# A two-layer graph network on one core: the test for exact counts, who zeroes the count matrix, where in-degrees are made, and one-hots by ScalarE

## The chip, the cores and the metric

One core of a Trainium2 chip. The metric is the device time of one execution in microseconds (us); of several runs the median is given. The engines are PE (TensorE), DVE (VectorE), ACT (ScalarE), POOL (GpSimd) and SP (SyncE, which here only issues DMAs).

## The reference

There are 1250 nodes with 512 features, and 21250 edges sorted by their destination `dst`. Two SAGE layers come first, then one message-passing layer with a GRU. Cut to what matters here:

```python
def sage_conv(x, src, dst, Wl, bl, Wr):
    summed = segment_sum(x[src], dst)
    cnt = segment_sum(ones, dst)
    return (summed / maximum(cnt, 1)[:, None]) @ Wl.T + bl + x @ Wr.T
h = relu(layernorm(x))
x = x + relu(sage_conv(relu(sage_conv(h, ..., Wl0, bl0, Wr0)), ..., Wl1, bl1, Wr1))
```

The third layer (edges' messages, GRU, batch norm) follows; no instruction of it is touched.

## The kernel before

The nodes are ten tiles of 128 (NT = 10, the last one padded). The kernel doesn't gather for the SAGE layers. It builds the count matrix `AT` (source node by destination node, 10 x 128 rows by 1280 columns, fp32): an entry is the number of edges from that source to that destination. A layer is then `u = h Wl` followed by `AT^T u`, a division by the in-degree, and `h Wr` added.

**Building `AT`.** The edges are 166 whole tiles of 128 (FULL) and a tail of two; ET = 167 counts the tail, for which the last 128 edges are loaded. For each whole tile DVE makes two one-hots in fp16 (`tile_hots`, lines 828 to 833): `hot_b`, 128 x 128, the place of the source within its block, and `hot_k`, 128 x 320, the block and the destination within a 32-wide window. PE multiplies them into `psG` (`count_tile`, L1249); three tiles share one accumulation, which DVE adds into `AT` (`add_counts`, L835 to L846). The one-hots have a ring of RB = 4 buffers; the semaphore `hot_used` counts the tiles that PE has done. The general way (L864) does the tail tile at tile 20.

**What goes between.** The order is written out by hand. DVE's loop over the tiles (L898 to L920) has the layer norm, the tables of edges (`edge_tables`, at tile 10), the splitting of transposed weights and features into a high and a low fp32r part (`lo_part`), and from tile 75 on the low part of `u`. PE's loop (L1277 to L1291) has the transposes (`job`) at odd tiles 35 to 61 and from tile 64 on the product for `u` in steps of three matmuls (`step_u`). ACT makes the high parts (`hi_part`, `u_out`) and the normalised features (`make_h`); in its own order it does first all of the jobs' high parts (L537) and then the ten of `u` (L546).

**The exact test.** `edge_tables` takes the minima and maxima of `dst` for each tile, L801 compares the maximum of a tile with the minimum of the next, L802 with that of the tile 32 further; both over ET tiles. If destinations aren't sorted, or one node's edges might be too many, `tab[80]` becomes 1 and is read as `exact` by DVE and PE (L936, L1329). With `exact` > 0, `u_whole` (L927) adds the high and the low part of `u` to fp32 in ten operations and PE multiplies `AT` by it in fp32 (L1319); the profile shows each such call as two matmul passes. Otherwise PE multiplies `AT_r`, the same bytes read as fp32r, by the high and by the low part (L1324, L1325).

**After the counts.** DVE adds the last counts, makes `column_sums` 0 and 1 (L924), then `u_whole(0)`. In `product_sv` (L1300) PE multiplies by `Wr`, waits for `u_whole`, makes the in-degree of one node tile as a product of the column sums with ones (L1314, layer 0 only), and then the block of L1319. DVE turns the in-degree into a reciprocal (`counts_of`), sums columns two tiles ahead, and adds up the layer's output (`sage_sum`).

**The start.** SP loads the indices; POOL makes constants and zeroes `AT` with one memset (L431); ACT issues the loads of `x` once the indices are there (L484 to L487); DVE converts the indices (L718, L719), reduces them (L720 to L725) and builds tables until the first one-hot.

Of the kernel before, what the change touches and what calls it, by code (L numbers as in the profile page):

```python
# [5 lines left out]
P = 128  # L6
N = 1250
# [3 lines left out]
NT = -(-N // P)  # L11
NP = NT * P
LAST = N - (NT - 1) * P
KC = D // P
ET = -(-E // P)
FULL = E // P
# [28 lines left out]
GA = 3  # L45
# [6 lines left out]
RB = 4  # L52
GENERAL_AT = 20
U_AT = 64
# [3 lines left out]
QB = 3  # L58

# [5 lines left out]
FIRST_H = KC  # L67
# [34 lines left out]
def build_gnn(nc, x, src, dst, edge_attr, Wl0, bl0, Wr0, Wl1, bl1, Wr1, W1, b1, W2, b2, W_ih, W_hh,  # L102
# [9 lines left out]
    with ExitStack() as ctx:  # L112
# [77 lines left out]

        AT_r = Part(at_at, 50 * KB)("AT_r", [P, NT, NP], f32r)
        u_at = sage.at
# [25 lines left out]
        def inside(at, nbytes):  # L218
# [44 lines left out]
        keyA = keyed("keyA", [P, NA * GA], f32)  # L263
        from_w = keyed("from_w", [P, NWA], f32)
        one_b = keyed("one_b", [P, P], f16)
        one_k = keyed("one_k", [P, NT * AW], f16)
# [25 lines left out]
        names = """idx_zero idx_loaded x_loaded const at_zero ends_made rows_made tables ends_bcast  # L292
            tab_ready tab2_ready hot_ready hot_used a_added one_ready one_used one_step one_added one_all
            asum_made cnt_done cnt_out ln_stats ln_sqrt ln_ready
# [34 lines left out]
        def _(sp):  # L329
# [14 lines left out]
            def stage_weights(w):  # L344
                if STAGED.index(w):

                    sp.wait_ge(S["tr_pe"], LAST_JOB[STAGED[STAGED.index(w) - 1]] + 1)
                rows_of = weight_rows[w]
                sp.dma_start(stage[:, :, 0:rows_of.shape[1]], rows_of.rearrange("(b p) k -> p b k", p=P))\
                  .then_inc(S["staged"], 16)  # L350

            sp.wait_ge(S["idx_loaded"], 16 * 8)
            stage_weights("Wl0")
            sp.wait_ge(S["x_loaded"], 32)
# [56 lines left out]
        def _(pool):  # L411
# [18 lines left out]
            pool.memset(ones1[:, :], 1.0).then_inc(S["const"], 1)  # L430
            pool.memset(AT[:, :, :], 0.0).then_inc(S["at_zero"], 1)  # L431
            pool.iota(iota[:, :], pattern=[[1, P]], base=0, channel_multiplier=0,
# [49 lines left out]
        def _(act):  # L482
            act.wait_ge(S["const"], 1)
            act.wait_ge(S["idx_loaded"], 16 * 8)  # L484
            act.dma_start(xt[:, 0:NT - 1, :], x[0:(NT - 1) * P, :].rearrange("(n p) d -> p n d", p=P))\
               .then_inc(S["x_loaded"], 16)
            act.dma_start(xt[0:LAST, NT - 1, :], x[(NT - 1) * P:N, :]).then_inc(S["x_loaded"], 16)  # L487
            def ln_root(k):
# [47 lines left out]
            make_h(1)  # L536
            for name, k in JOBS[FIRST_H:PHASE_A]:  # L537
                hi_part(name, k)
                if name == "h" and k + 2 < NT:
                    make_h(k + 2)  # L540

            def u_out(layer, n):
                act.wait_ge(S["u_done"], layer * NT + n + 1)
                act.activation(u_hi[:, n, :], bank[n % 2], ACT.Copy).then_inc(S["u_out"], 1)

            for n in range(NT):  # L546
                u_out(0, n)

# [159 lines left out]
        def _(dve):  # L708
# [84 lines left out]
            def edge_tables():  # L793
# [4 lines left out]


                link(dve.tensor_copy(line[0:1, 0, :], psT[1][0:1, 0:ET]))  # L800
                dve.tensor_tensor(line[0:1, 1, 0:ET - 1], psT[1][0:1, 256:255 + ET], line[0:1, 0, 1:ET], ALU.subtract)  # L801
                link(dve.tensor_tensor(line[0:1, 2, 0:ET - 32], psT[1][0:1, 256:224 + ET], line[0:1, 0, 32:ET],  # L802
                                       ALU.subtract))
                dve.tensor_reduce(ordered[0:1, 0:1], line[0:1, 1, 0:ET - 1], AX.X, ALU.max)
                link(dve.tensor_reduce(ordered[0:1, 1:2], line[0:1, 2, 0:ET - 32], AX.X, ALU.max))
                link(dve.tensor_scalar(ordered[0:1, 2:3], ordered[0:1, 0:1], 0.0, None, ALU.is_gt))
# [21 lines left out]
            def tile_hots(t):  # L828
                if t >= RB:
                    dve.wait_ge(S["hot_used"], t - RB + 1)  # L830
                dve.tensor_scalar(hot_b[t % RB][:, :], iota16[:, 0:P], placeF[:, t:t + 1], None, ALU.is_equal)  # L831
                dve.tensor_scalar(hot_k[t % RB][:, :], iota16[:, :], keyA[:, t:t + 1], None, ALU.is_equal)\  # L832
                   .then_inc(S["hot_ready"], 1)

            def add_counts(g):  # L835
                base = dve.value_load(tab[0:1, g:g + 1], min_val=0, max_val=A_MAX)
                dve.wait_ge(S["hot_used"], TRIPLE_OF[g][-1] + 1)
                if g:
                    dve.wait_ge(S["a_added"], g)
                else:  # L840
                    dve.wait_ge(S["at_zero"], 1)
                if GA * g + GA + 1 > GENERAL_AT:
                    dve.wait_ge(S["one_all"], 1)
                o = AT[:, :, bass.ds(base, AW)]
                dve.tensor_tensor(o, psG[g % 2].rearrange("p (s d) -> p s d", s=NT), o, ALU.add)\  # L845
                   .then_inc(S["a_added"], 1)  # L846
# [76 lines left out]
            dve.wait_ge(S["a_added"], NA)  # L923
            column_sums(0)  # L924
            column_sums(1)

# [8 lines left out]

            exact = dve.value_load(tab[0:1, 80:81], min_val=0, max_val=1)  # L936
            u_whole(0)
            dve.wait_ge(S["bias_loaded"], 16 * 6)

# [9 lines left out]
            for n in range(NT):  # L949
                if n < KC:  # L950
                    lo_part("Wl1", n)
                counts_of(n)
                if n + 2 < NT:
                    column_sums(n + 2)
                sage_sum(0, n)
                if n:
                    lo_part("g", n - 1)
# [236 lines left out]
        def _(pe):  # L1194
# [54 lines left out]
            def count_tile(t):  # L1249
                g = t // GA  # L1250
                if t % GA == 0 and g >= 2:
                    pe.wait_ge(S["a_added"], g - 1)
                pe.wait_ge(S["hot_ready"], t + 1)
                pe.matmul(psG[g % 2], hot_b[t % RB][:, :], hot_k[t % RB][:, :], start=t == TRIPLE_OF[g][0],  # L1254
                          stop=t == TRIPLE_OF[g][-1]).then_inc(S["hot_used"], 1)
# [44 lines left out]
            def product_sv(layer, n):  # L1300
# [7 lines left out]
                if n == 0:  # L1308
                    pe.wait_ge(S["u_whole"], layer + 1)
                if layer == 0:  # L1310
                    pe.wait_ge(S["asum_made"], n + 1)
                    if n >= 2:
                        pe.wait_ge(S["cnt_out"], n - 1)
                    pe.matmul(bank[n % 2][:, 0:1], asum[n % 2], ones1[:, :], start=True, stop=True)\  # L1314
                      .then_inc(S["cnt_done"], 1)
                o = bank[2 + n % 2]
# [5 lines left out]
                with pe.Else():  # L1322
                    for s in range(NT):
                        pe.matmul(o, AT_r[:, s, n * P:(n + 1) * P], u_hi[:, s, :], start=s == 0, stop=False)  # L1324
                        last = pe.matmul(o, AT_r[:, s, n * P:(n + 1) * P], u_lo[:, s, :],  # L1325
                                         start=False, stop=s == NT - 1)
                    last.then_inc(S["sv_done"], 1)

            exact = pe.value_load(tab[0:1, 80:81], min_val=0, max_val=1)  # L1329
# [212 lines left out]
```

## Time and profile before

| | |
|---|---|
| Median of 3 runs (lowest to highest) | 918.04 us (917.89 to 919.01) |
| The profiled execution | 917.12 us |
| Its span, first to last instruction | 915.2 us |
| Mean granted TensorE clock | 0.98 of full speed |
| PE busy | 823.7 us (90%), 3461 matmuls |
| DVE busy | 586.8 us (64%) |
| ACT busy | 319.7 us (35%) |
| POOL busy | 243.0 us (27%) |

A busy share is a mean over stages with different limits. Matmuls are pipelined, so the duration of one is longer than the distance from one to the next; a rate is read from a run of them in the chain of waits. In the chain "PEq", "DVEq" are the sequencers of an engine, and "issue" is time in which it waited for nothing that the profile shows. Durations below come from the profiled execution.

### The profile page before, as it was taken

The page shows a single profiled execution, that of the slowest core. Times are in us where ns is not written, and L with a number is a line of the kernel's source. Part 1 is how long each engine was busy: PE and PEld are TensorE (multiplying, and loading weights), DVE is VectorE, ACT ScalarE, POOL GpSimd, SP SyncE. Part 2 cuts the span into 40 slices and gives each one's busy share as a digit, 9 for nine tenths or more (in the row PEclk, how much of TensorE's full clock was granted, in tenths as well). Part 3 has the DMA queues.
Part 4 walks back from the last instruction along what each step waited for, and adds up shares of the span by engine and source line. Part 5 has one row for each costly group of instructions (what it writes and reads, how often), then busy time and mean ns, then how long its engine had stood idle before and what let it go on. Part 6 is the DMA issues. An engine that isn't in the chain of part 4 may idle for free.

```text
span 915.2 us, 10438 instructions
## 1 busy us (share of the span) xinstructions
PE 823.7 (90%) x3461; PEld 580.0 (63%) x3461; DVE 586.8 (64%) x1073; ACT 319.7 (35%) x618; POOL 243.0 (27%) x233
## 2 busy tenths in 40 slices
PE   2467886999999799998979999999999989999995
PEld 1134443555568455555857777777777878888884
DVE  6899996444323422234659999999997453232587
ACT  2452110110012000003338888888885241111210
POOL 5000000000000000002447777777760000044453
PEclk9989997999999999999989999999999999999998
DMA  6111000010001002002868888888880201110243
GB/s 201 24 47 46 1 1 1 1 47 1 0 1 58 28 19 69 24 21 92 299 197 258 262 260 247 252 250 243 248 265 28 69 9 46 47 47 1 81 138 124
DMA packets 56581, 92.69 MB, mean 101 GB/s; under 512 B 6132, under 2 KB 27880, under 8 KB 56526
## 3 DMA queue, kind: packets, MB, share of 16 engines
q0 software_dynamic: 13360, 43.79, 15.6%
q1 hardware_dynamic: 37598, 37.82, 13.4%
q10 hardware_dynamic: 5568, 10.36, 3.2%
q8 instruction: 32, 0.52, 0.2%
q14 instruction: 23, 0.19, 0.1%
HBM read 81.53 MB, written 10.42 MB: 100 GB/s over the span
## 4 chain that ended last, share of the span: by engine, by line
PE 67%; issue 14%; DVE 14%; DVEq 3%; DMA 2%; POOL 1%; ACT 0%; SPq 0%; ACTq 0%; POOLq 0%
PE ps L1234 25%; PE ps L1319 11%; PE ps L1373 5%; PE ps L1375 4%; PE ps L1374 4%; PE ps L1386 4%; PE ps L1387 4%; DVE hot_k L832 3%; PE ps L1459 2%; PE ps L1227 2%; DVE hot_b L831 2%; DVE AT L845 2%; PE ps L1362 2%; DVEq L934 2%; DMA p_table<-va 1%
## 5 line engine op out<-in xcount | busy, mean ns | idle before, releaser
L1319 PE MATMUL ps<-u_all,AT 128*128 128x512 f32 x400 | 179.2, 604 | 4.6 <-DVEq L934 4.6
L452 POOL DMA_INDIRECT gathered<-p_table,srcI x167 | 158.0, 946 | 68.5 <-issue 49.4
L1319 PEld LDWEIGHTS ps<-u_all,AT 128*128 128x128 f32 x400 | 76.6, 194 | 93.8 <-issue 93.1
L439 POOL TENSOR_TENSOR xt<-x,h 128x512 f32<-128x512 f32 x10 | 13.1, 1320 | 425.7 <-ACT h L581 425.7
L945 DVE TENSOR_TENSOR va<-ps,bl_b 128x512 f32<-128x512 f32 x20 | 13.8, 692 | 146.8 <-PE ps L1319 146.8
L998 DVE TENSOR_TENSOR ps<-ps,gathered 128x1024 f32<-128x1024 f32 x84 | 101.9, 1214 | 2.3 <-PE ps L1375 2.3
L1006 DVE SCALAR_TENSOR_TENSOR m_lo<-ps,m_hi 128x1024 fp32r<-128x1024 f32 x84 | 100.6, 1198 | 0.0
L601 ACT ACTIVATE m_hi<-ps 128x1024 fp32r<-128x1024 f32 x84 | 85.4, 1017 | 8.2 <-DVE ps L998 6.9
L1254 PE MATMUL ps<-hot_k,hot_b 128*128 128x320 f16 x166 | 50.6, 334 | 30.1 <-DVE hot_k L832 29.3
L1373 PE MATMUL ps<-W1b_hi,eaT_hi 128*128 128x512 f32 x167 | 73.7, 441 | 0.9 <-DVE m_lo L1006 0.7
L1386 PE MATMUL ps<-m_hi,hot 128*128 128x512 f32 x167 | 66.2, 396 | 0.8 <-DVE m_lo L1006 0.8
L1374 PE MATMUL ps<-W1b_lo,eaT_hi 128*128 128x512 f32 x167 | 66.4, 398 | 0.0
L1375 PE MATMUL ps<-W1b_hi,eaT_lo 128*128 128x512 f32 x167 | 66.4, 398 | 0.0
L1387 PE MATMUL ps<-m_lo,hot 128*128 128x512 f32 x167 | 65.9, 395 | 0.0
L1234 PE MATMUL ps<-slotA_hi,hT_hi 128*128 128x512 f32 x152 | 61.1, 402 | 1.0 <-DVE hT_lo L790 1.0
L1234 PE MATMUL ps<-slotA_hi,hT_lo 128*128 128x512 f32 x152 | 59.4, 391 | 0.0
L1234 PE MATMUL ps<-slotA_lo,hT_hi 128*128 128x512 f32 x152 | 59.3, 390 | 0.0
L607 ACT ACTIVATE apart<-iota,dstR 128x128 f32<-128x128 f32 x167 | 57.8, 395 | 1.4
L1254 PEld LDWEIGHTS ps<-hot_k,hot_b 128*128 128x128 f16 x166 | 15.6, 99 | 65.2 <-DVE hot_k L832 36.3
L466 POOL TENSOR_TENSOR ta<-ta,rn 128x512 f32<-128x512 f32 x10 | 12.9, 1294 | 140.9 <-DVE ta L1159 140.9
L1234 PE MATMUL ps<-slotB_hi,hT_hi 128*128 128x512 f32 x120 | 50.3, 419 | 0.0
L555 ACT ACTIVATE ht<-za 128x512 f32<-128x512 f32 x10 | 6.3, 632 | 121.1 <-DVE za L946 121.1
(240 smaller groups left out, 1652.4 us busy)
## 6 DMA issues: line engine op xcount, KB each, us to landing
ea<-in_edge_attr SPq DMA_DIRECT2D x83, 128.0 KB, 4.0
stage<-in_L_gnn_W_hh SPq DMA_DIRECT2D x3, 1024.0 KB, 5.3
stage<-in_L_gnn_W_ih SPq DMA_DIRECT2D x3, 1024.0 KB, 5.4
gathered<-p_table,srcI POOLq DMA_INDIRECT x167, 4.1
h_stash<-h ACTq DMA_DIRECT2D x10, 256.0 KB, 4.6
p_table<-va ACTq DMA_DIRECT2D x10, 256.0 KB, 3.5
xh_stash<-xt SPq DMA_DIRECT2D x10, 256.0 KB, 8.9
te<-h_stash SPq DMA_DIRECT2D x10, 256.0 KB, 2.9
```

The source lines that it names most:

```text
L452: pool.indirect_dma_start(out=gathered[b][:, j * D:(j + 1) * D], out_offset=None, in_=p_table[:, :], in_offset=bass.IndirectOffsetOnAxis(a ...
L601: act.activation(m_hi[n % MB][:, 0:w], psQ[n % QB][:, 0:w], ACT.Relu).then_inc(S["m_hi"], 1)
L998: dve.tensor_tensor(psQ[n % QB][:, 0:k], psQ[n % QB][:, 0:k], gathered[n % GB][:, 0:k], ALU.add)\
L1006: dve.scalar_tensor_tensor(m_lo[n % MB][:, 0:w], psQ[n % QB][:, 0:w], 0.0, m_hi[n % MB][:, 0:w].bitcast(f32), ALU.max, ALU.subtract).then_ ...
L1234: last = pe.matmul(o, lhs[a](kc), rhs[b](kc), start=start and kc == 0 and p == 0, stop=stop and kc == KC - 1 and p == 2)
L1254: pe.matmul(psG[g % 2], hot_b[t % RB][:, :], hot_k[t % RB][:, :], start=t == TRIPLE_OF[g][0], stop=t == TRIPLE_OF[g][-1]).then_inc(S["hot_ ...
L1319: last = pe.matmul(o, AT[:, s, n * P:(n + 1) * P], u_all[:, s, :], start=s == 0, stop=s == NT - 1)
L1373: pe.matmul(o, hi[:, e], W1b_hi[:, :], start=True, stop=False)
L1374: pe.matmul(o, hi[:, e], W1b_lo[:, :], start=False, stop=False)
L1375: last = pe.matmul(o, lo[:, e], W1b_hi[:, :], start=False, stop=True)
L1386: pe.matmul(psR, h, m_hi[n % MB][:, j * D:(j + 1) * D], start=i == 0 and j == 0, stop=False)
L1387: last = pe.matmul(psR, h, m_lo[n % MB][:, j * D:(j + 1) * D], start=False, stop=i == PAIRS_OF[g] - 1 and j == tiles_of(n) - 1)
```

## The change

- **The test**: L801 to L805 compare whole tiles only (FULL, not ET), and 31 tiles further, not 32.
- **Zeroing**: POOL's memset is taken away; ACT writes the ten slices of `AT` as fp32r, a copy of a broadcast element with scale 0, as soon as the first constants are there. The first add waits for ten increments of `at_zero`. The two loads of `x` go from ACT's queue to SP's, ahead of Wl0.
- **In-degrees behind**: the column sum of node tile 0 comes after `u_whole(0)`, and each further one after `sage_sum` of the tile before; PE makes the in-degree product after the block, not ahead of it. `AT_r` is gone, `AT` is read as fp32r in its place.
- **One-hots by ACT**: for tiles 43, 46, ... 163 (41 of them) ACT makes `hot_b` with two instructions (the distance from the place, then 1 minus it, cut at 0), two turns ahead of the tile; PE waits for it. ACT's orders for jobs and for `u` become one loop over the tiles.

```diff
+def by_act(t):
+    return t >= 42 and t % GA == 1
...
-        AT_r = Part(at_at, 50 * KB)("AT_r", [P, NT, NP], f32r)
...
+        far = keyed("far", [P, P], f16)
...
             sp.wait_ge(S["idx_loaded"], 16 * 8)
+            sp.wait_ge(S["const"], 1)
+            sp.dma_start(xt[:, 0:NT - 1, :], x[0:(NT - 1) * P, :].rearrange("(n p) d -> p n d", p=P))\
+              .then_inc(S["x_loaded"], 16)
+            sp.dma_start(xt[0:LAST, NT - 1, :], x[(NT - 1) * P:N, :]).then_inc(S["x_loaded"], 16)
             stage_weights("Wl0")
...
-            pool.memset(AT[:, :, :], 0.0).then_inc(S["at_zero"], 1)
...
-            act.wait_ge(S["idx_loaded"], 16 * 8)
-            act.dma_start(xt[:, 0:NT - 1, :], x[0:(NT - 1) * P, :].rearrange("(n p) d -> p n d", p=P))\
-               .then_inc(S["x_loaded"], 16)
-            act.dma_start(xt[0:LAST, NT - 1, :], x[(NT - 1) * P:N, :]).then_inc(S["x_loaded"], 16)
+            for s in range(NT):
+                act.activation(AT[:, s, :].bitcast(f32r), ident[:, 1:2].to_broadcast([P, NP]), ACT.Copy, scale=0.0)\
+                   .then_inc(S["at_zero"], 1)
...
-            for name, k in JOBS[FIRST_H:PHASE_A]:
-                hi_part(name, k)
-                if name == "h" and k + 2 < NT:
-                    make_h(k + 2)
...
-            for n in range(NT):
-                u_out(0, n)
+            def place_hot(t):
+                i = (t - 42) // GA
+                if i:
+                    act.wait_ge(S["hot_b_ready"], i)
+                act.activation(far[:, :], iota16[:, 0:P], ACT.Abs, bias=placeF[:, t:t + 1], scale=-1.0)\
+                   .then_inc(S["hot_b_far"], 1)
+                act.wait_ge(S["hot_b_far"], i + 1)
+                act.wait_ge(S["hot_used"], t - RB + 1)
+                act.activation(hot_b[t % RB][:, :], far[:, :], ACT.Relu, bias=1.0, scale=-1.0)\
+                   .then_inc(S["hot_b_ready"], 1)
+
+            for t in range(35, FULL):
+                if 35 <= t < 35 + 2 * (PHASE_A - FIRST_H) and t % 2:
+                    name, k = JOBS[FIRST_H + (t - 35) // 2]
+                    hi_part(name, k)
+                    if name == "h" and k + 2 < NT:
+                        make_h(k + 2)
+                if t >= U_AT + 7 and (t - U_AT - 7) % NT == 0 and (t - U_AT - 7) // NT < NT:
+                    u_out(0, (t - U_AT - 7) // NT)
+                if t + 2 < FULL and by_act(t + 2):
+                    place_hot(t + 2)
...
-                dve.tensor_tensor(line[0:1, 1, 0:ET - 1], psT[1][0:1, 256:255 + ET], line[0:1, 0, 1:ET], ALU.subtract)
-                link(dve.tensor_tensor(line[0:1, 2, 0:ET - 32], psT[1][0:1, 256:224 + ET], line[0:1, 0, 32:ET],
+                dve.tensor_tensor(line[0:1, 1, 0:FULL - 1], psT[1][0:1, 256:255 + FULL], line[0:1, 0, 1:FULL],
+                                  ALU.subtract)
+                link(dve.tensor_tensor(line[0:1, 2, 0:FULL - 31], psT[1][0:1, 256:225 + FULL], line[0:1, 0, 31:FULL],
                                        ALU.subtract))
...
-                dve.tensor_scalar(hot_b[t % RB][:, :], iota16[:, 0:P], placeF[:, t:t + 1], None, ALU.is_equal)
+                if not by_act(t):
+                    dve.tensor_scalar(hot_b[t % RB][:, :], iota16[:, 0:P], placeF[:, t:t + 1], None, ALU.is_equal)
...
-                    dve.wait_ge(S["at_zero"], 1)
+                    dve.wait_ge(S["at_zero"], NT)
...
-            column_sums(0)
-            column_sums(1)
+
+            exact = dve.value_load(tab[0:1, 80:81], min_val=0, max_val=1)
...
-            exact = dve.value_load(tab[0:1, 80:81], min_val=0, max_val=1)
             u_whole(0)
+            column_sums(0)
...
                 counts_of(n)
-                if n + 2 < NT:
-                    column_sums(n + 2)
                 sage_sum(0, n)
+                if n + 1 < NT:
+                    column_sums(n + 1)
...
                 pe.wait_ge(S["hot_ready"], t + 1)
+                if by_act(t):
+                    pe.wait_ge(S["hot_b_ready"], (t - 42) // GA + 1)
...
-                if layer == 0:
-                    pe.wait_ge(S["asum_made"], n + 1)
-                    if n >= 2:
-                        pe.wait_ge(S["cnt_out"], n - 1)
-                    pe.matmul(bank[n % 2][:, 0:1], asum[n % 2], ones1[:, :], start=True, stop=True)\
-                      .then_inc(S["cnt_done"], 1)
...
-                        pe.matmul(o, AT_r[:, s, n * P:(n + 1) * P], u_hi[:, s, :], start=s == 0, stop=False)
-                        last = pe.matmul(o, AT_r[:, s, n * P:(n + 1) * P], u_lo[:, s, :],
+                        pe.matmul(o, AT[:, s, n * P:(n + 1) * P].bitcast(f32r), u_hi[:, s, :], start=s == 0, stop=False)
+                        last = pe.matmul(o, AT[:, s, n * P:(n + 1) * P].bitcast(f32r), u_lo[:, s, :],
                                          start=False, stop=s == NT - 1)
                     last.then_inc(S["sv_done"], 1)
+                if layer == 0:
+                    pe.wait_ge(S["asum_made"], n + 1)
+                    if n >= 2:
+                        pe.wait_ge(S["cnt_out"], n - 1)
+                    pe.matmul(bank[n % 2][:, 0:1], asum[n % 2], ones1[:, :], start=True, stop=True)\
+                      .then_inc(S["cnt_done"], 1)
```

## Rows read from the trace of the kernel before

**Rows 1.** Table by stage: from:to, length, busy (count) of PE, PEld, DVE, ACT, POOL; clock, DMA.

```profile
77.30:136.00 58.70, 50.56 (x223) 27.06 (x223) 58.49 (x248) 5.97 (x10) 0.00 (x0) 1.00 0.00 1
136.00:148.60 12.60, 3.81 (x18) 3.01 (x19) 11.97 (x15) 0.60 (x1) 0.00 (x0) 0.74 0.00 0
148.60:272.00 123.40, 123.40 (x395) 68.90 (x396) 44.95 (x71) 12.39 (x23) 0.00 (x0) 0.99 0.03 9
```

**Rows 2.** Chain of waits, 138 to 306 us: start, length, what.

```profile
138.51 9.60 DVEq L934
148.75 10.49 PE ps L1319 x20
...
223.41 8.69 PE ps L1319 x20
...
281.84 16.39 PE ps L1234 x72
...
300.40 5.46 DVEq L934
```

**Rows 3.** Timeline of the first 24 us: start, length, engine, line, operation.

```profile
1.82 0.52 POOL L425 MEMSET xt<- 128x512 f32 x1
...
2.79 10.75 POOL L431 MEMSET AT<- 128x12800 f32 x1
...
5.58 8.04 DVE L718 CAST real_f<-real_i 39x128 f32<-39x128 int32 x1 [5.58 <-DMA real_i<-in_dst]
...
5.73 8.03 DVE L719 CAST dst_f<-dst_i 128x256 f32<-128x256 int32 x1
...
7.15 1.28 ACT L511 ACT_TABLE_LOAD   x1 [7.15 <-issue]
...
13.79 0.28 DVE L720 TENSOR_REDUCE ends<-dst_f 128x1 f32<-128x128 f32 x1
...
15.30 0.28 DVE L731 CAST src_f<-src_i 128x256 f32<-128x256 int32 x1
...
23.87 0.49 DVE L845 TENSOR_TENSOR AT<-ps,AT 128x320 f32 x1 [0.20 <-PE ps L1254]
```

**Rows 4.** Timeline, the layer norm's squares on ACT and their first user on DVE.

```profile
31.43 0.71 ACT L519 ACTIVATE va<-xt,sums 128x512 f32<-128x512 f32 x1
...
46.67 0.17 DVE L908 TENSOR_SCALAR mv<-sums 128x10 f32<-128x10 f32 x1
```

**Rows 5.** Timeline of ACT near 700 us: six fp32r copies, four of 1024 columns, two of 512.

```profile
699.82 4.95 ACT L667 ACTIVATE RT_hi<-Racc 128x1024 fp32r<-128x1024 f32 x6 [1.58 <-DVE Racc L1018]
```

**Rows 6.** Timeline at the two changes of stage, before the first blocks of L1319.

```profile
137.42 4.64 DVE L849 TENSOR_REDUCE stage<-AT 128x128 f32<-128x1280 f32 x2
...
139.30 0.39 PE L1234 MATMUL ps<-slotB_hi,hT_lo 128*128 128x512 f32 x1
...
301.00 0.39 PE L1234 MATMUL ps<-slotB_hi,hT_lo 128*128 128x512 f32 x1
```

**Rows 7.** Timeline of DVE in the counting stage; the distance between starts is the cost.

```profile
58.06 0.48 DVE L845 TENSOR_TENSOR AT<-ps,AT 128x320 f32 x1
58.46 0.68 DVE L790 TENSOR_TENSOR hT_lo<-ps,hT_hi 128x512 fp32r<-128x512 f32 x1
59.06 0.24 DVE L831 TENSOR_SCALAR hot_b<-iota,placeF 128x128 f16<-128x128 f16 x1
59.22 0.30 DVE L832 TENSOR_SCALAR hot_k<-iota,keyA 128x320 f16<-128x320 f16 x1
59.44 0.25 DVE L831 TENSOR_SCALAR hot_b<-iota,placeF 128x128 f16<-128x128 f16 x1
```

**Rows 8.** The same stretch, a job on PE and ACT behind it; then L607's group, by line.

```profile
58.22 0.63 PE L1227 MATMUL ps<-ident,ht 128*128 128x128 f32 x4
...
58.88 0.60 ACT L504 ACTIVATE hT_hi<-ps 128x512 fp32r<-128x512 f32 x1 [0.32 <-PE ps L1227]
59.37 0.81 ACT L527 ACTIVATE ht<-xt,shift,rstd 128x512 f32<-128x512 f32 x1
...
L607 ACT ACTIVATE apart<-iota,dstR 128x128 f32<-128x128 f32 x167 | 57.8, 395 | 1.4
```

More of the change, by code:

```diff
@@ L292, in build_gnn @@
         names = """idx_zero idx_loaded x_loaded const at_zero ends_made rows_made tables ends_bcast
-            tab_ready tab2_ready hot_ready hot_used a_added one_ready one_used one_step one_added one_all
+            tab_ready tab2_ready hot_ready hot_used a_added hot_b_ready hot_b_far one_ready one_used one_step one_added one_all
             asum_made cnt_done cnt_out ln_stats ln_sqrt ln_ready
@@ L800, in edge_tables @@
                 link(dve.tensor_copy(line[0:1, 0, :], psT[1][0:1, 0:ET]))
-                dve.tensor_tensor(line[0:1, 1, 0:ET - 1], psT[1][0:1, 256:255 + ET], line[0:1, 0, 1:ET], ALU.subtract)
-                link(dve.tensor_tensor(line[0:1, 2, 0:ET - 32], psT[1][0:1, 256:224 + ET], line[0:1, 0, 32:ET],
+                dve.tensor_tensor(line[0:1, 1, 0:FULL - 1], psT[1][0:1, 256:255 + FULL], line[0:1, 0, 1:FULL],
+                                  ALU.subtract)
+                link(dve.tensor_tensor(line[0:1, 2, 0:FULL - 31], psT[1][0:1, 256:225 + FULL], line[0:1, 0, 31:FULL],
                                        ALU.subtract))
-                dve.tensor_reduce(ordered[0:1, 0:1], line[0:1, 1, 0:ET - 1], AX.X, ALU.max)
-                link(dve.tensor_reduce(ordered[0:1, 1:2], line[0:1, 2, 0:ET - 32], AX.X, ALU.max))
+                dve.tensor_reduce(ordered[0:1, 0:1], line[0:1, 1, 0:FULL - 1], AX.X, ALU.max)
+                link(dve.tensor_reduce(ordered[0:1, 1:2], line[0:1, 2, 0:FULL - 31], AX.X, ALU.max))
                 link(dve.tensor_scalar(ordered[0:1, 2:3], ordered[0:1, 0:1], 0.0, None, ALU.is_gt))
```

## The prediction

> **What bounds the kernel now.** I began with the table by stage, to see which engine never rests in which stretch. While the counts are built (77 to 136 us) DVE is busy 58.49 of 58.70 us, so DVE sets the pace there; from 148.6 to 272 us PE is busy the whole 123.40 us; between them lies a stretch of 12.6 us with PE nearly idle and DVE busy [rows 1]. The chain of waits then says what those stretches consist of. In each of the two SAGE layers ten blocks of 20 passes of line 1319 stand on it, one for each node tile: 8.69 us each, but 10.49 us for the first of a layer, which comes after an idle stretch; behind a plain `product` the same engine does 72 matmuls of 512 columns in 16.39 us, 0.228 us each, against 0.434 for a pass of a block. Ahead of each first block there is a wait for line 934, 9.60 and 5.46 us, which is DVE adding `u_hi` and `u_lo` [rows 2]. Last I read the first 24 us in order of time: DVE's two casts begin at 5.6 us and both end at 13.6 to 13.8, just as POOL's memset of `AT` ends; the same kind of cast takes 0.28 us at 15.30 [rows 3]. Three things are therefore on the path that the change touches: the casts, line 1319 with what it waits for, and DVE's work per tile of edges.
>
> **Part 1, the test.** Tile 166 of the minimum row is not a tile of its own: it is the last 128 edges over again, all but two of them edges of tile 165. With sorted destinations the maximum of tile 165 exceeds that minimum (by 7 for the reference's destinations; no other pair of neighbours exceeds), so the old test says "not sorted" and `exact` is 1. The trace agrees: line 1319 ran, lines 1324 and 1325 did not. Over the 166 whole tiles nothing is positive, and no node spans 31 tiles, so `exact` becomes 0 and the other branch runs for the first time. It does 20 calls for each node tile, `AT` against `u_hi` and `u_lo`, as fp32r. No row shows this very pair; the nearest is line 1234, of the same types and shape with a load of its own for each call, at 0.228 us. A block then costs 20 x 0.228 = 4.55 us. The lower bound is the same (nothing of 512 columns runs faster here), the upper one two passes per call, which is a rival below.
> - 18 blocks: 18 x (8.69 - 4.55) = 74.5 us, all on PE and on the path.
> - Two first blocks: 2 x (10.49 - 4.55) = 11.9 us. Of that 2 x 1.8 is the lower clock: 0.74 was granted between 136 and 148.6 us, a mix of the levels 1.2 and 2.4 GHz, after PE had stood idle [rows 1]. With the wait gone, PE has no such idle stretch there.
> - The additions of line 932 fall away, and the two column sums ahead of them (4.64 us) are moved behind. PE ends its first product at 139.30 + 0.23 = 139.53 us [rows 6], and the first block began at 148.75: 9.2 us. DVE needs only a register load and a drain after its last add, which ends at 137.4; PE's product is what is late next.
> - In layer 1 the product ends at 301.23 [rows 6] and the wait at 305.86 [rows 2]: 4.6 us.
>
> **Part 2, in-degrees behind.** Costed at nothing beyond the column sums named above. A sum takes 4.64 / 2 = 2.32 us [rows 6] and PE now wants it after a product and a block, 2.73 + 4.55 = 7.3 us. If that cover were gone, up to 2.3 us for each node tile would show. For the last node tile three tiny DVE operations come between the block and the transposes of `g`; the next product (2.73 us) covers them. I allow 0 to 1 us.
>
> **Part 3, zeroing by ACT.** The second cast would end at 5.73 + 0.28 = 6.01 us and line 720 start at 6.04 in place of 13.79: 7.75 us, carried by everything behind it on DVE. The next thing that could be late is the zero itself, which the first add wants at 23.87 - 7.75 = 16.12. ACT may start when line 425 ends (2.34), perhaps after its table load (1.28), so by 3.62 [rows 3]. Nearest price: line 667 writes 5120 fp32r columns in six instructions in 4.95 us [rows 5], so 12,800 columns in ten take at most 4.95 x 2.5 = 12.4, end 16.0. No stall by 0.1 us. Below, a gain of the whole 7.75; above, 2 us of it lost should a slice take longer. ACT's stores could hold DVE as POOL's did; but DVE's `hot` operations keep their 0.16 and 0.22 us spacing while ACT runs [rows 7, 8]. The two x loads move from ACT's queue to SP's, ahead of Wl0 and behind the index loads. The users: ACT's squares, the last of which start at 31.43, for a DVE instruction at 46.67 [rows 4], now about 38.9. Cover 6.8 us; were x later by more than that, DVE would wait. Wl0 is wanted at tile 22, more than 10 us after it can land. POOL's remaining constants come 10.7 us earlier and nobody waits for them.
>
> **Part 4, the place one-hot by ACT.** 41 tiles (43, 46, ... 163). DVE saves the spacing of one `hot_b`, 0.16 us [rows 7], 41 x 0.16 = 6.6 us if DVE keeps setting the pace: ten tiles of 0.38, 3.3 adds of 0.40 and one split of 0.60 make 5.7 us, and it would be 5.2. Against this: PE waits for ACT, and behind that wait stand its count, its jobs and its steps of `u`; ACT waits in order too. Tiles 43, 49, 55 and 61 follow a `hi_part` on ACT in the same turn of its loop. From a job's start ACT takes 0.66 to begin, 0.60 for `hi_part`, and at most 2 x 0.395 for Abs and Relu: 2.05 us [rows 8] until PE may count, where DVE needs 2 x 0.38 + 0.40 + 0.60 - 0.16 = 1.6. That is 0.45 late, four times, and 0.8 more at tile 49 behind a `make_h` (line 527's length, [rows 8]): 2.6 us. From tile 64 on only `u_out` stands before the one-hot, at tiles 73, 103, 133, 163: up to 0.60 + 0.79 = 1.4 each, 5.6 if nothing of it is absorbed by the ring of four buffers. So between 6.6 saved and 8.2 lost; DVE's saving and ACT's delays nearly cancel, and I take 0.
> The Trainium skill ("ScalarE: Activation LUTs", Rules for kernel authors) speaks against this part: it would leave relu and simple elementwise work to VectorE. The rows agree as to the price of one instruction, 0.395 against 0.16 to 0.25 us. By the rule each of the 41 tiles is dearer; by the rows it is so only where PE waits for it.
>
> **Sum.** 74.5 + 11.9 + 9.2 + 4.6 + 7.75 + 0 = 108.0 us. The profiled execution took 917.12 us (span 915.2); it becomes 809.1. The median of the runs is 918.04, 0.92 above, so I forecast 810.0.
>
> **The rivals.**
> - *The one-hot on ACT decides.* Each of the 41 tiles costs 2 x 0.395 in place of 0.16 on the path: 41 x 0.63 = 26 us, 836. For it: both instructions are longer than DVE's, and ACT has the conversions as well. Against: the Abs needs nothing but `placeF`, the Relu can go as soon as the tile four back is counted, and ACT is idle nine tenths of 77 to 136 us (5.97 of 58.70 [rows 1]). 0.05.
> - *The start gains little.* Slices take twice as long as line 667 says, the zero ends near 28, and the first add waits 12 us: 822. Or DVE's casts wait behind ACT's stores and the 7.75 stay: 818. The Trainium skill ("SBUF — State Buffer", SBUF: two separate sides) says that VectorE and GpSimd share a port pair under a lock and that ACT has ports of its own; by that, only the first form is possible, and the casts in [rows 3] agree with its first half. 0.04.
> - *The test still says 1.* Then only the start, the column sums and nothing else: 918 - 7.75 - 4.6 = 906. 0.01.
> - *Slower.* The fp32r call on a tile that holds fp32 takes two passes of 0.434 as line 1319's do, so each of 200 calls of a layer costs 0.87: a block is 17.4 us, 20 blocks 20 x 8.7 = 173 us more, less 21.6 for waits and start: 1070. It decides from 0.49 us for one call, where 20 blocks of 9.8 eat up the 21.6 as well. For it: this branch has never run in the trace. Against: line 1234's operands are fp32r tiles that ACT and DVE wrote, and each call there is one pass. 0.02.
>
> **How the numbers follow.** The forecast has 0.87, and 0.01 is left for a time within 0.2% of before (about what a measurement of this kernel can tell from no change). Its range: 810 - 6.6 - 1 = 802; up, 8.2 for part 4, 1 for part 2 and part of the 2 for the start, 820, which also takes in the case of casts that still wait. Faster by over 0.2%: 0.87 + 0.05 + 0.04 + 0.01 = 0.97; slower 0.02.
>
> **What would show it.** Line 718's cast under 1 us and line 720 near 6 us; line 1324/1325 with 400 matmuls spaced 0.228 and line 1319 gone; no wait for line 934 on the chain; the first block of each layer as long as the others; `at_zero` not among DVE's waits; from 43 on PE waiting for `hot_b` by ACT at tiles 49 and 73 and hardly elsewhere. The prediction is wrong if blocks are longer than 5 us, if PE pauses at the new in-degree product, or if the stretch from tile 43 to the last add changes by more than 8 us.

## The result, and the profile after

The changed kernel takes **820.54 us** (median of four runs, 820.14 to 820.88), the kernel before 918.13 beside it: a ratio of 0.8935, 95% interval 0.892 to 0.8951. The forecast was 810.0 with a range of 802 to 820; the direction was right, and the time lies 10.5 us above the forecast, just outside the range. The profiled execution took 820.88 us (span 819.1), against a sum of 809.1. Beside the first four experiments two of seven executions of the kernel before ran slowly (986.23 and 1095.48 us); they are left out of everything below.

The first view is the timeline of the first 16 us: start, length, engine, line, operation.

```profile
0.74 1.28 ACT L494 ACT_TABLE_LOAD   x1 [0.74 <-PEq L1556]
...
2.37 11.70 ACT L494 ACTIVATE AT<-ident 128x1280 fp32r<-128x1280 f32 x10 [0.35 <-POOL xt L435]
...
5.42 0.22 DVE L741 CAST real_f<-real_i 39x128 f32<-39x128 int32 x1 [5.42 <-DMA real_i<-in_dst]
5.56 0.28 DVE L742 CAST dst_f<-dst_i 128x256 f32<-128x256 int32 x1
...
5.87 0.29 DVE L743 TENSOR_REDUCE ends<-dst_f 128x1 f32<-128x128 f32 x1
...
15.95 0.49 DVE L871 TENSOR_TENSOR AT<-ps,AT 128x320 f32 x1 [0.20 <-PE ps L1282]
```

The casts take 0.22 and 0.28 us where they took 8.04 and 8.03 [rows 3], and the first reduction starts at 5.87 in place of 13.79: 7.92 us, forecast 7.75. ACT loaded its table while it waited for POOL, and its ten slices end at 14.07, before the first add wants them; that add waits only for PE, as before [rows 3]. It starts 7.92 us earlier than it did.

The chain of waits from the last tile of edges to the second product, and two lines of groups by line (busy time, mean ns of one):

```profile
135.40 0.40 ACT far L554
...
135.82 0.32 ACT hot_b L558
...
136.28 0.57 PE ps L1282 x3
...
137.84 2.74 PE ps L1260 x12
140.58 0.23 PE ps L1346
140.80 0.23 PE ps L1347
...
145.11 0.12 PE ps L1354 x2
...
145.72 2.76 PE ps L1260 x12
```

```profile
L1347 PE MATMUL ps<-u_lo,AT 128*128 128x512 f32 x200 | 77.9, 389 | 0.0
L1346 PE MATMUL ps<-u_hi,AT 128*128 128x512 f32 x200 | 77.9, 389 | 0.0
```

`exact` is 0: lines 1346 and 1347 ran 200 times each, and the line of the old blocks (1319 of before) has no counterpart in the trace. A block goes from 140.58 to 145.11, 20 calls in 4.53 us, 0.23 apart (an instruction's length of 389 ns overlaps the next; its distance is the cost). It stands directly behind the product: the wait for line 934 [rows 2] is gone, and the in-degree product (line 1354) takes 0.12 us and waits for nothing. In layer 1 the chain shows the same:

```profile
248.12 2.74 PE ps L1260 x12
250.86 0.23 PE ps L1346
```

The first chain shows the surprise: it enters the first product through ACT's one-hot, and the first block starts at 140.58, 8.2 us earlier than before [rows 2], where 7.75 + 9.2 = 16.95 were forecast. All that the start had gained is lost again before that point. The table by stage (from:to, length, then busy time and count of PE, PEld, DVE, ACT, POOL; granted clock, DMA share, GB/s) shows where:

```profile
47.00:75.20 28.20, 18.00 (x86) 12.20 (x87) 23.09 (x77) 18.64 (x39) 0.00 (x0) 0.68 0.17 62
75.20:136.80 61.60, 50.61 (x222) 28.73 (x222) 54.19 (x213) 28.21 (x76) 0.00 (x0) 0.95 0.00 1
140.58:217.10 76.52, 76.52 (x373) 64.28 (x373) 46.11 (x67) 11.04 (x20) 0.00 (x0) 1.00 0.05 15
```

DVE, which in before was busy 58.49 of 58.70 us here [rows 1], now rests 7.4 of 61.60 us and 5.1 of 28.20. It doesn't set the pace any more. In the first of these stretches TensorE was granted 0.68 of its clock, so a mix of 1.2 and 2.4 GHz. The waits of PE from 47 to 75.2 us and then from 75.2 to 137 us (us in total, times, longest; one at 75.19, of 0.88, is in both):

```profile
PE ps L1282 <- ACT hot_b L558: 7.1, 6, 1.8
...
PE ps L1282 <- ACT hot_b L558: 9.1, 8, 1.3
```

One of the later ones, in order of time, and the list of all matmuls after 80 us that waited for ACT:

```profile
81.73 0.31 PE L1282 MATMUL ps<-hot_k,hot_b 128*128 128x320 f16 x1
...
81.92 0.60 ACT L548 ACTIVATE u_hi<-ps 128x512 fp32r<-128x512 f32 x1 [4.06 <-PE ps L1299]
...
82.42 0.39 ACT L554 ACTIVATE far<-iota,placeF 128x128 f16<-128x128 f16 x1
...
82.84 0.31 ACT L558 ACTIVATE hot_b<-far 128x128 f16<-128x128 f16 x1
...
83.29 0.43 PE L1282 MATMUL ps<-hot_k,hot_b 128*128 128x320 f16 x2 [1.26 <-ACT hot_b L558]
...
94.91 0.30 PE L1282 MATMUL ps<-hot_k,hot_b 128*128 128x320 f16 x1 [1.05 <-ACT hot_b L558]
...
101.03 0.43 PE L1282 MATMUL ps<-hot_k,hot_b 128*128 128x320 f16 x2 [1.26 <-ACT hot_b L558]
...
112.54 0.30 PE L1282 MATMUL ps<-hot_k,hot_b 128*128 128x320 f16 x1 [1.07 <-ACT hot_b L558]
...
118.67 0.43 PE L1282 MATMUL ps<-hot_k,hot_b 128*128 128x320 f16 x2 [1.26 <-ACT hot_b L558]
...
130.17 0.30 PE L1282 MATMUL ps<-hot_k,hot_b 128*128 128x320 f16 x1 [1.05 <-ACT hot_b L558]
...
136.28 0.57 PE L1282 MATMUL ps<-hot_k,hot_b 128*128 128x320 f16 x3 [1.25 <-ACT hot_b L558]
```

ACT had been idle for 4.06 us when `u_out` came, and could have made the place one-hot of tile 73 in that time; but in its program that one-hot stands behind `u_out`. So it ran 0.60, 0.39 and 0.31 us in a row while PE stood. The seven waits belong to tiles 73, 94, 103, 124, 133, 154 and 163: for 73, 103, 133 and 163 both stand in one turn of ACT's loop, for 94, 124 and 154 `u_out` is the last thing that ACT does in the turn before.

### The profile page after: what moved, and what is told of

Read it like the earlier page. It is cut to its first block, busy times and chain, and to the rows that moved or that the text cites. A ratio compares the mean times of both kernels' runs of the same rounds, so it can differ in the third digit from the quotient of the medians.

```text
span 819.1 us, 10531 instructions
## 1 busy us (share of the span) xinstructions
PE 744.4 (91%) x3461; PEld 583.9 (71%) x3461; DVE 562.1 (69%) x1012; ACT 358.3 (44%) x710; POOL 232.5 (28%) x232
## 4 chain that ended last, share of the span: by engine, by line
PE 72%; issue 12%; DVE 11%; ACT 2%; DMA 2%; DVEq 1%; POOL 1%; SPq 0%; ACTq 0%; POOLq 0%
PE ps L1260 27%; PE ps L1401 5%; PE ps L1403 5%; PE ps L1402 5%; PE ps L1414 5%; PE ps L1415 5%; PE ps L1347 3%; PE ps L1346 3%; PE ps L1253 3%; PE ps L1487 3%; PE ps L1299 3%; PE ps L1282 2%; PE ps L1390 2%; DVE AT L871 1%; DVE hot_k L858 1%
## 5 line engine op out<-in xcount | busy, mean ns | idle before, releaser
L1347 PE MATMUL ps<-u_lo,AT 128*128 128x512 f32 x200 | 77.9, 389 | 0.0
L1346 PE MATMUL ps<-u_hi,AT 128*128 128x512 f32 x200 | 77.9, 389 | 0.0
L1260 PE MATMUL ps<-slotB_hi,hT_hi 128*128 128x512 f32 x120 | 48.2, 402 | 0.0
L1260 PE MATMUL ps<-slotB_hi,hT_lo 128*128 128x512 f32 x120 | 46.8, 390 | 0.0
L1260 PE MATMUL ps<-slotB_lo,hT_hi 128*128 128x512 f32 x120 | 46.8, 390 | 0.0
```

Source lines behind the costliest of these rows:

```text
L1260: last = pe.matmul(o, lhs[a](kc), rhs[b](kc), start=start and kc == 0 and p == 0, stop=stop and kc == KC - 1 and p == 2)
L1346: pe.matmul(o, AT[:, s, n * P:(n + 1) * P].bitcast(f32r), u_hi[:, s, :], start=s == 0, stop=False)
L1347: last = pe.matmul(o, AT[:, s, n * P:(n + 1) * P].bitcast(f32r), u_lo[:, s, :], start=False, stop=s == NT - 1)
```

## The experiments

The kernel before took 921.72, 922.13 and 920.72 us (medians) beside the three groups of runs, 2.6 to 4.0 us more than beside the changed kernel; its single executions lie between 917.66 and 923.23. So the comparison that I trust most is a place in the profiled execution that all of these share: when the first product of the SAGE blocks, `product(0, 0)`, stands on the chain, or, where it doesn't, when its matmuls start. The chain's line for it, in this order: no one-hot on ACT; from tile 64 on; up to tile 61; ahead; PE kept busy; the changed kernel again.

```profile
129.64 2.76 PE ps L1260 x12
131.37 2.76 PE ps L1260 x12
134.33 2.76 PE ps L1260 x12
124.67 2.76 PE ps L1260 x12
135.33 2.77 PE ps L1260 x12
135.74 2.74 PE ps L1260 x12
```

**No one-hot on ACT.**

```
 def by_act(t):
-    return t >= 42 and t % GA == 1
+    return False
```

> The changed kernel with no one-hot by ACT: DVE makes all 166, the rest as changed. Theory A (the one-hots on ACT cost the counting stage about 9 us, because they stand behind conversions in ACT's order and PE waits for them): about 811.5 us, 810.5 to 813. Rival B (the stage lost its time to something else: ACT's new loop, the moved loads, the clock): 818 or more.

812.26 us (812.13 to 814.78), ratio 0.8823 [0.8803, 0.8844]; the product starts at 129.64 us in place of 137.84. Part 4 as it is made costs 8.2 us there. What is left is the forecast without part 4, late by 0.6 us (129.64 against 131.80 - 2.73 = 129.07). The clock from 47 to 75.2 us is 0.94 here, in place of 0.68. The profiled execution took 814.78 us, but what it has above the median lies behind the product: from x1 (the second layer's output, where the third layer begins) to the end it takes 497.55 us, the changed kernel 495.49.

**ACT's one-hots from tile 64 on alone** (line 65: `t >= 63`, and the two indices counted from 63).

> ACT makes the one-hots of the 34 tiles 64 to 163 only, none beside the transposes of tiles 41 to 61. Theory A (the loss is mainly where a conversion of a job stands before the one-hot): 812 to 814.5, the late part costing 1 to 3 us more than no one-hot by ACT. Rival C (each one-hot on ACT costs its share, 34 of 41): 818 to 819.5.

814.35 us (813.69 to 815.02), ratio 0.8844 [0.8823, 0.8866]; the product starts at 131.37. The 34 later one-hots cost 1.7 us. PE waits for ACT seven times, 7.9 us, while DVE saves 34 x 0.16 = 5.4: if that saving arrives in full, 7.1 of the 7.9 reach the product (5.4 + 1.7).

**Those up to tile 61 alone.**

```
-    return t >= 42 and t % GA == 1
+    return 42 <= t < 63 and t % GA == 1
```

> ACT makes the place one-hot only for tiles 43, 46, ... 61 (seven tiles), in the changed kernel's order; from 64 on DVE makes them all. Theory (most of the cost of part 4 arises early, where ACT's hi_part and make_h stand ahead of the one-hot and PE's granted clock falls to 0.68): between 47 and 75 us the clock stays near 0.7, about 6 of the 8.3 us remain, product(0,0) ends near 135.5 to 136.5 and the time is 817 to 819 us. Rival (the nine later waits behind u_out, 10.2 us in all, carry it): those waits are gone, the product ends near 131 and the time is 812 to 814 us, as without any one-hot on ACT.

817.58 us (816.21 to 819.27), ratio 0.8878 [0.8843, 0.8913]; the product starts at 134.33. Seven one-hots cost 4.7 us, 34 cost 1.7. The theory held in the time and in where most of the loss arises; but of the loss 4.7 us remain where it named about 6, and the product ends at 137.09, 0.6 us later than it named. (Two of the nine later waits that the rival counts belong to tiles 61 and 64.) From 66 to 75.2 us this execution was granted 0.50, that is 1.2 GHz throughout:

```profile
66.00:75.20 9.20, 6.60 (x27) 5.03 (x28) 6.69 (x22) 5.44 (x12) 0.00 (x0) 0.50 0.32 114
```

**All 41 on ACT, but ahead in its order.** `place_hot` moves from the end of the turn to its head, one tile further ahead:

```
             for t in range(35, FULL):
+                if t + 3 < FULL and by_act(t + 3):
+                    place_hot(t + 3)
...
-                if t + 2 < FULL and by_act(t + 2):
-                    place_hot(t + 2)
...
```

> All 41 one-hots stay on ACT, but each is issued three turns ahead and at the head of the turn, before that turn's conversions, so it needs only the tile four back. Theory A (place in ACT's order): PE's waits for ACT's one-hots nearly vanish; 806 to 812. Rival C (the two instructions are simply too much work for ACT): 817 or more.

808.82 us (807.18 to 809.79), ratio 0.879 [0.8768, 0.8812]. The product starts at 124.67, 5.0 us earlier than with no one-hot on ACT: of the 6.6 us that DVE saves, most arrive. DVE is busy throughout again and PE was granted its full clock (first row; the second is PE's waits for ACT from 47 to 137 us):

```profile
47.00:75.20 28.20, 19.08 (x114) 11.73 (x114) 28.20 (x101) 21.48 (x49) 0.00 (x0) 1.00 0.21 71
```

```profile
PE ps L1282 <- ACT hot_b L558: 1.5, 3, 0.5
```

The two instructions are as long as before, and none was taken away; only their place in ACT's queue differs (the head of the turn, and one tile further ahead; no run here parts the two). This version beats both kernels.

**PE kept busy.** The changed kernel with one more matmul of 512 columns per tile from 44 to 72, into a PSUM bank that nobody reads then:

```
                     job(name, k)
+                if 44 <= t < 73:
+                    pe.matmul(bank[5], weights("Wl0")[0](0)[:, 0:P], weights("Wl0")[0](0), start=True, stop=True)
```

> The changed kernel with one extra matmul of 512 columns on PE after each of the tiles 44 to 72, whose result nobody reads. Theory D (the lower granted clock between 47 and 75 us, 0.68 against 0.93 before, makes up a good part of the loss): the clock there is above 0.9, a set of four transposes takes 0.44 and not 0.87 us, 815 to 818. Rival: ACT sets the pace and the clock only follows: 820 to 824, the extra matmuls partly on the path.

818.58 us (816.76 to 820.45), ratio 0.8893 [0.886, 0.8925]; the product starts at 135.33. The clock is 1.00 where it was 0.68, although PE has 29 matmuls more to do:

```profile
47.00:75.20 28.20, 20.38 (x114) 13.85 (x115) 24.27 (x83) 19.54 (x41) 0.00 (x0) 1.00 0.21 73
```

PE still waits for ACT's `hot_b` 12 times, 12.7 us. So at full clock 135.33 - 129.64 = 5.7 us are left, 1.7 of them late and 4.0 early. What the 29 matmuls themselves cost is in this, so the waits cost at most that much, and the low clock was worth at least the 2.5 us between this product and the first profile's. The time is 0.6 us above the theory's range and below the rival's.

**The changed kernel again, and the order ahead again, on one chip** (no edit to either). Two of the runs below had been granted 0.97 and 0.95 between 66 and 75.2 us, though their code up to there is the changed kernel's, which had 0.56. Is the low clock this kernel's?

> The changed kernel itself, unedited, beside its version with the one-hots ahead. Open: how much of the loss in the counts is the granted clock between 66 and 75 us, which was 0.56 in its profile but 0.95 and 0.97 in two kernels whose code up to there is the same. Theory (the clock falls at times, not every time; the waits on ACT are there always): where 0.95 or more is granted in that stretch, product(0,0) starts near 135.3 us in place of 137.6 and the execution takes about 818.5; where 0.56, 820.5. Rival (it belongs to this kernel): 0.56 again, and 137.6. In both PE waits for ACT's hot_b some 12 times or more, 13 to 16 us in all.

819.32 us (818.64 to 820.67), ratio 0.8903 [0.887, 0.8936]. The product starts at 135.74 (chain), 2.1 us earlier than in the first profile, and the span is 816.8 in place of 819.1. PE waits for ACT 12 times, 14.9 us. The clock is 0.80 from 47 to 75.2 us, and 0.78 from 66 us on:

```profile
66.00:75.20 9.20, 5.62 (x30) 3.79 (x30) 7.15 (x24) 6.48 (x15) 0.00 (x0) 0.78 0.31 108
```

So the waits belong to the kernel and how far the clock falls to the execution. Over the whole stretch from 47 to 75.2 us the two runs below had 0.80 as well, and their product starts where this one does, within 0.3 us; the first profile, with 0.68, is the one that stands apart. 0.78 lies between the two cases that the expectation named, and the time it predicted for the better one (818.5) was missed by 0.8 us.

> The version with ACT's one-hots ahead of hi_part and u_out once more, on the same chip as the changed kernel. Theory: the clock between 47 and 75 us stays at 0.95 or more, product(0,0) starts near 124.5 us, the time is 807 to 810 us, 9 to 12 below the changed kernel beside it. Rival (the gain seen was the chip's, not the order's): within 4 us of the changed kernel.

808.99 us (808.4 to 809.81), ratio 0.8789 [0.8757, 0.8821]: 10.3 us below the changed kernel on the same chip. The product starts at 125.48, 1 us later than expected; the clock from 47 to 75.2 us is 0.94, a little under what was expected. That is the clock with no one-hot on ACT (0.94), whose product starts 4.2 us later. The gain is the order's.

**The zeroing on POOL again.** ACT's ten slices go, and POOL has its memset of `AT` back; the loads of x stay on SP.

```
             pool.memset(ones1[:, :], 1.0).then_inc(S["const"], 1)
+            pool.memset(AT[:, :, :], 0.0).then_inc(S["at_zero"], NT)
...
```

> Only the zeroing goes back to POOL's memset; the x loads stay on SP's queue. Theory (part 3's 7.75 us reached the end in full and the loss lies in part 4 alone): the casts end at 13.6 to 13.8 us again, every tile starts 7.9 us later, and the time is 820.5 + 7.9 = 828.4 us. Rival (the counts' loss comes with the early start: ACT's conversions and PE meet earlier, and a late start would be caught up): under half of it shows, 821 to 824 us.

829.27 us (828.42 to 829.81), ratio 0.9003 [0.897, 0.9036], 8.7 above the changed kernel's 820.54, or 9.95 above its second measurement. DVE's casts are as long as in before:

```profile
2.79 10.75 POOL L441 MEMSET AT<- 128x12800 f32 x1
...
5.48 8.14 DVE L739 CAST real_f<-real_i 39x128 f32<-39x128 int32 x1 [5.48 <-DMA real_i<-in_dst]
5.62 8.13 DVE L740 CAST dst_f<-dst_i 128x256 f32<-128x256 int32 x1
```

The first product starts at 143.71, 7.97 us after that of the changed kernel's second profile. The two had the same clock, 0.80, in the stretch 28.2 us long from 54.9 us here and from 47 there. (Against the first profile, with 0.68, it is 5.87 us.) So the start's 7.9 us do reach the first product, and the loss in the counts does not come from starting early. That the whole time came within 0.9 us of 828.4 is in part luck: behind x1 this execution takes 497.89 us, the second profile of the changed kernel 495.33.

**The old test again.** The differences and maxima of the test run over tile 166 once more; nothing else differs. One of the four lines:

```
...
-                dve.tensor_reduce(ordered[0:1, 0:1], line[0:1, 1, 0:FULL - 1], AX.X, ALU.max)
+                dve.tensor_reduce(ordered[0:1, 0:1], line[0:1, 1, 0:ET - 1], AX.X, ALU.max)
...
```

> Only the two differences and maxima of the test go back to the old ranges, so exact is 1 again and u_whole adds u_hi and u_lo. Theory (terms of part 1: 18 x 4.14 + 2 x 5.94, and about 4.6 us for the additions ahead of each layer's first block): blocks of 8.69 us, the wait for the additions on the chain, 820.5 + 74.5 + 11.9 + 4.6 + 4.6 = 916 us. Rival (the branch alone, its wait being covered by the product and the in-degrees behind): 820.5 + 20 x 4.14 = 903 us.

914.34 us (913.72 to 917.29), ratio 0.9931 [0.99, 0.9962]: the test carries 93.8 us of 97.6 (914.34 against 820.54), or 95.0 against the second measurement. Its chain:

```profile
137.80 5.46 DVEq L959
...
143.43 10.29 PE ps L1340 x20
...
157.07 8.58 PE ps L1340 x20
```

The wait for the additions is back, and the first block behind it takes 10.29 us, the second 8.58, in the pattern of [rows 2].

**In-degrees ahead again.** Two column sums stand before `u_whole` on DVE, the others go two tiles ahead, and the in-degree's wait and matmul stand before the block on PE (line 1343 here).

```
             dve.wait_ge(S["a_added"], NA)
+            column_sums(0)
+            column_sums(1)
...
             u_whole(0)
-            column_sums(0)
...
```

> Only part 2 is undone: two column sums ahead of u_whole on DVE, the in-degree matmul ahead of the block on PE. exact stays 0. Theory (the two sums of 2.32 us stand ahead of the drain that PE waits for; PE's product covers some 2 us of them): the first block starts 2 to 3 us later, the end of layer 0 gains 0.4, and the time is 822 to 823.5 us. Rival (in-degrees behind is what makes DVE's adds at the end of layer 0 late, and the product covers the sums): 820 to 820.5 us, no difference.

824.72 us (824.0 to 826.65), ratio 0.8961 [0.8927, 0.8995], 4.2 above the changed kernel (5.4 above its second measurement), so both theories named too little. The chain and then the timeline of PE and DVE say why:

```profile
136.83 3.84 DVEq L962
...
141.14 0.50 PE ps L1353
...
142.97 0.43 PE ps L1353
143.40 0.43 PE ps L1354
```

```profile
137.93 0.39 PE L1261 MATMUL ps<-slotB_hi,hT_lo 128*128 128x512 f32 x1
140.72 0.38 PE L1343 MATMUL ps<-ones,stage 128*128 128x1 f32 x2 [2.40 <-DVEq L962]
...
135.96 4.65 DVE L875 TENSOR_REDUCE stage<-AT 128x128 f32<-128x1280 f32 x2
```

PE waits 2.40 us for the two sums, as the theory said. The block behind this pause takes 6.43 us (141.14 to 147.57) in place of 4.53; seven of its calls take 0.43 us each, and the granted clock, 1.00 from 137 us up to there, is 0.74 from 141.1 to 147.6. The theory had left out these 1.9 us, which follow a pause of 2.4.

## Why the prediction missed

**The step that failed is Part 4: "DVE's saving and ACT's delays nearly cancel, and I take 0".** They don't; at the first product it costs 8.2 us in the first profile (137.84 against 129.64 with no one-hot on ACT) and 6.1 in the second (135.74). The mechanism was named (ACT works in order, and PE waits for the one-hot behind `hi_part`, `make_h` and `u_out`); its terms were too small, and one was left out. The forecast's own sign shows it: PE was to wait for ACT at tiles 49 and 73 and hardly elsewhere, and it waits at 13 tiles. The terms:
- *Late, from tile 64 on.* I had four tiles at up to 1.4 us, 5.6. I had looked only for turns of ACT's loop that hold both `u_out` and a one-hot, and missed tiles 94, 124 and 154, where the one-hot opens the turn's work after `u_out` has closed the turn before. There are seven waits of 1.05 to 1.26 us. By the run with the tiles from 64 on alone, some 7.1 us of such waits are on the path; less 5.4 saved, 1.7 us lost.
- *Early, tiles 43 to 61.* I had 0.45 us four times and 0.8 once, 2.6. Up to tile 64 PE waits 0.72 to 1.84 us, six times, 7.1 us in all. At full clock they leave at most 4.0 us after DVE's saving of 7 x 0.16 = 1.1, so 5.1 in all; with the seven tiles alone on ACT (clock 0.67) 4.7 were left. I had priced one chain from a job to the next one-hot and set it against DVE's turn; but by the program's order PE's next job stands behind the tile that is late, and ACT's next `hi_part` behind that job, so a delay there isn't made up before the next. That is argued; no run shows this link by itself.
- *The granted clock.* I had nothing for it here, although I had used it as a term at the first block. PE stood more between 47 and 75 us, and was granted 0.68; with no one-hot on ACT it was 0.94. Eight of the fourteen jobs there had their transposes at 1.06 us in place of 0.60 to 0.63 (two of fourteen with no one-hot on ACT), and these stand in the same loop. It is worth 2.1 us between the two profiles of the changed kernel, whose clocks were 0.68 and 0.80, and at least 2.5 against a clock of 1.00.

So 5.1 + 7.1 + about 2.5 lost against 6.6 saved: 8.1. These terms are differences of the same few product starts, so that they close is no check. A check is the two parts by themselves: 4.7 for the seven tiles and 1.7 for the 34 make 6.4, near the second profile's 6.1; the 1.8 that the first has beyond it go with a lower clock (from 75.2 to 79 us it still had 0.50, where the run with the seven tiles had 0.79 and the second profile 0.64), but no run shows them by themselves. My upper end of 8.2 lost (1.6 net) was no upper end, for it was the sum of the waits that I had found, not a bound on those that I had not. That the range came within 0.6 us of the time is luck: it took in the 8.2 without the 6.6 saved.

**The rest of the 11.8 us** between the sum, 809.1, and the profile, 820.88. Up to the first block 8.8 (140.58 against 148.75 - 7.75 - 9.2 = 131.80). The ten blocks of layer 0 take 76.52 us, forecast 119.35 - 9 x 4.14 - 5.94 = 76.15: 0.4. From there to the end of the 72 matmuls of the next products 0.45 more than before (30.58, was 30.13); from these to x1 0.6 more than forecast (75.89, forecast 123.06 - 47.8 = 75.26); and behind x1 1.6 more than before (495.53, was 493.91). Most of the last is one product behind a pause of PE: in the changed kernel it had a clock of 0.64 (639.6 to 644.3 us), before of 1.00 (737.5 to 742.5). The chain's line for it, changed and before:

```profile
639.66 4.58 PE ps L1260 x12
737.59 2.99 PE ps L1234 x12
```

This product took 4.22 to 5.46 us in all ten experiments, the old test's among them. Why it is slower in all of these than in the one profile of the kernel before stays open.

**Part 1 held.** 20 calls take 4.53 us, forecast 4.55; the branch that had never run goes at the rate of line 1234. With the old test alone the time is 914.34, where its terms give 820.5 + 95.6 = 916.

**Part 2** cost nothing on PE (0.12 us, no wait), and at the end of layer 0 at most the 0.45 us above; I had allowed 0 to 1. Undone, it costs 4.2 to 5.4 us: 2.4 of waiting for the column sums, and 1.9 in the block behind that wait, at a clock of 0.74.

**Part 3 held**, 7.92 us for 7.75. The zero was ready 2 us earlier than I had it, as the table load ran ahead of the wait, a slice started right behind POOL's signal, and the ten took 11.70 us, not 12.4. DVE's casts ran at 0.22 and 0.28 us while ACT wrote, and at 8.14 beside POOL's memset. The Trainium skill ("SBUF — State Buffer", SBUF: two separate sides) gives VectorE and GpSimd a shared port pair and ACT ports of its own; these rows agree.

**The rivals.** "The one-hot on ACT decides" at 26 us was wrong in size and in cause: by its price 41 tiles would each pay, PE waits at 13, and with the same 82 instructions ahead in the queue the kernel is faster than without them. The other rivals had no part in it; the fp32r call is one pass. The Trainium skill ("ScalarE: Activation LUTs", Rules for kernel authors) would leave relu to VectorE. Against the changed kernel it is right by 8 us (812.26, all on DVE); against the order ahead it is not (808.82, 41 tiles on ACT). Here the measurement decides for ACT, as long as the one-hot stands where ACT has nothing that waits in front of it.

## What to carry to other kernels

When work moves to an engine that is mostly idle, its idle share says little: write down that engine's order around each moved instruction, over the border of a loop's turn too, and look for an instruction in front of it that waits for somebody else. Put the moved work ahead of that, as early as its buffer allows; here this alone turned a loss of 6 to 8 us into a gain of 3 to 5. And where two engines feed each other in a loop, count a delay in every turn, and add what the other engine's clock loses while it stands.

## What the runs showed of the hardware

The granted clock is no property of the program alone: four executions with the same instructions up to there, but for two ranges of the test in one, had 0.56, 0.78, 0.95 and 0.97 of it between 66 and 75.2 us, and the first product's matmuls began between 135.3 and 137.6. Between 47 and 75.2 us it was 0.68 in the first of them and 0.80 in the others. More work for PE can be free: with 29 further matmuls the clock of that stage was 1.00, and the product started 2.5 us earlier than in the first profile and 0.4 earlier than in the second. And a pause of 2.4 us on PE cost another 1.9 behind it, at a clock of 0.74.
